# Decoder with mixture of experts: the third stage's software pipeline split in four parts instead of three

**Profile.** The page is one execution under the profiler, slowest core; times in us unless marked ns, Lnnn a source line. Parts: engine busy times, 40 slices in busy tenths (PEclk is TensorE's granted clock), DMA queues, the critical chain, the costliest instruction groups (busy, mean ns, idle before and its releaser), DMA issues.

```text
span 4511.8 us, 65511 instructions
## 1 busy us (share of the span) xinstructions
PE 3775.0 (84%) x23808; PEld 2987.3 (66%) x23808; DVE 2363.7 (52%) x5172; ACT 1389.0 (31%) x2643; POOL 723.1 (16%) x598
## 2 busy tenths in 40 slices
PE   5777777776689998998899687777759999999998
PEld 3555555564566676666667455555548888888887
DVE  4554455453365556556555434454455555555556
ACT  1333232232234323433333222222223333333332
POOL 0000000000111111111111000000013333333333
PEclk8888888888788998999899776776669999999999
DMA  3112212203665766576566111011030000000001
GB/s 96 28 28 46 46 37 46 46 17 121 130 177 144 151 182 179 137 162 180 161 145 170 58 45 38 29 48 34 15 104 11 14 10 10 14 10 12 12 10 38
DMA packets 155527, 332.32 MB, mean 74 GB/s; under 512 B 21290, under 2 KB 67370, under 8 KB 147250
## 3 DMA queue, kind: packets, MB, share of 16 engines
q1 hardware_dynamic: 155442, 331.19, 28.6%
HBM read 259.28 MB, written 71.86 MB: 73 GB/s over the span
## 4 chain that ended last, share of the span: by engine, by line
issue 48%; PE 38%; DVE 6%; POOL 5%; ACT 2%; DMA 1%; SPq 1%; POOLq 0%; DVEq 0%; ACTq 0%
PE PS L2170 16%; PE PS L2181 8%; PE PS L1530 2%; PE PS L1653 1%; PE PS L1633 1%; POOL rstd L455 1%; PE PS L1628 1%; PE PS L419 1%; PE PS L1535 1%; POOL xb L1333 1%; POOL xb L1325 1%; POOL q_low L1316 1%; POOL k_low L1316 1%; PE PS L1136 1%; PE PS L1512 1%
## 5 line engine op out<-in xcount | busy, mean ns | idle before, releaser
L386 DVE TENSOR_REDUCE neg_max<-PS 128x4 f32<-128x1024 f32 (+1 forms) x384 | 432.0, 1132 | 265.4 <-PE PS L210 262.7
L359 ACT ACTIVATE prob<-PS 128x512 f32<-128x512 f32 (+1 forms) x768 | 389.9, 560 | 352.5 <-PE PS L238 351.6
L2252 DVE SCALAR_TENSOR_TENSOR acc<-PS,route,acc 128x256 f32<-128x256 f32 x1088 | 451.4, 477 | 51.3 <-PE PS L2181 47.0
L455 POOL TENSOR_TENSOR rstd<-var_eps,minus_half 128x2 f32<-128x2 f32 (+1 forms) x128 | 95.8, 748 | 2329.9 <-DVE var_eps L442 2329.9
L2301 POOL TENSOR_TENSOR h_low<-hidden_t,h_high 128x512 fp32r<-128x512 f32 x272 | 352.6, 1296 | 722.8 <-ACT h_high L2218 722.8
L2170 PE MATMUL PS<-x_high,w_high 128*128 128x512 f32 x1088 | 427.8, 393 | 26.5 <-DVEq L2288 26.5
L2170 PE MATMUL PS<-x_low,w_high 128*128 128x512 f32 x1088 | 427.3, 393 | 0.0
L2170 PE MATMUL PS<-x_high,w_low 128*128 128x512 f32 x1088 | 423.9, 390 | 0.0
L2243 DVE TENSOR_TENSOR hidden_t<-silu_g,PS 128x512 f32<-128x512 f32 x272 | 187.3, 689 | 426.1 <-ACT silu_g L2216 426.1
L2216 ACT ACTIVATE silu_g<-PS 128x512 f32<-128x512 f32 x272 | 162.8, 598 | 546.8 <-PE PS L2170 546.8
L2181 PE MATMUL PS<-w_high,h_high 128*128 128x256 f32 x1088 | 307.2, 282 | 6.7 <-POOL h_low L2301 6.7
(11 more groups left out here) (330 smaller groups left out, 6974.5 us busy)
## 6 DMA issues: line engine op xcount, KB each, us to landing
w_down<-in_f_down SPq DMA_DIRECT2D x32, 1408.0 KB, 9.7
w_up<-in_f_up SPq DMA_DIRECT2D x32, 1028.0 KB, 11.2
w_qkv<-in_f_qkv SPq DMA_DIRECT2D x32, 898.0 KB, 13.0
stacked_k<-scratch_k_high SPq DMA_DIRECT2D x96, 256.0 KB, 14.9
w_out<-in_f_out SPq DMA_DIRECT2D x32, 640.0 KB, 15.2
stacked_q<-scratch_q_high SPq DMA_DIRECT2D x64, 256.0 KB, 8.0
w_expert<-in_experts SPq DMA_DIRECT2D x34, 384.0 KB, 3.0
stacked_k<-scratch_k_low SPq DMA_DIRECT2D x48, 256.0 KB, 21.0
```

The costliest lines, as they stand in the source:

```text
L359: act.activation(prob[:, n % PROBS, :, 0:win], src, ACT.Exp, scale=scale).then_inc(a["exp"].sem, 1)
L386: dve.tensor_reduce(neg_max[:, h:h + 2, :].rearrange("p h q -> p (h q)"), src, AX.X, ALU.max, negate=True).then_inc(a["max"].sem, 1)
L2252: last = dve.scalar_tensor_tensor(out=acc[:, tile, :], in0=PS[:, 4 + 2 * (n % 2) + t // 2, (t % 2) * DIM:(t % 2 + 1) * DIM], scalar=route4 ...
```

**Timings so far.**

| | us |
|---|---|
| median of 3 runs | 4509.24 (4504.56 to 4521.37) |
| profiled execution, its own time | 4513.74 |
| its span | 4511.8 |
| TensorE busy (matmul) | 3775.0, 84% |
| VectorE busy | 2363.7, 52% |
| ScalarE busy | 1389.0, 31% |
| GpSimd busy | 723.1, 16% |

**Task.**

```python
# first part: causal attention with one head, then the norm
q, k, v = jnp.split(x @ W_qkv, 3, axis=-1)
attn = softmax(where(causal, -inf, q @ k.T / 16))
x = _layernorm(x + attn @ v)

# second part: mLSTM-like mixing of x (queries) with ctx (keys, values), 4 heads of 64
ig, fg = gates of concat([x, ctx, ctx]);  log_fg = log_sigmoid(fg);  cs = cumsum(log_fg)
log_D = where(lower triangle, cs - cs.T, -inf) + ig.T
max_log_D = max(log_D);  D = exp(log_D - max_log_D)
C = (qh @ kh.T / sqrt(64)) * D
h = (C / (max(abs(sum(C)), exp(-max_log_D)) + eps)) @ vh
h = per-head normalised h * outnorm_scale
x = _layernorm(x + h)

# third part: logits = x @ gate_w.T -> sigmoid, best 2 of 4 groups, best 8 experts, weights
```

**Modification.** The pipeline gets four parts: with `step` from -1, the projections, scores, maxima and exponentials of pass `step + 1` (`ahead`), the rest of the attention and the gates of pass `step` (`first`), the mixing of pass `step - 1` (`mixed`), and of pass `step - 2` (`behind`) the second half of the mixing's last norm, the turned result, the logits and the expert choice. A step begins with the turned probabilities and ends with the exponentials of the next pass. `mix_values` is split, so that a tile is turned (`mix_turn`) some helpers before it is multiplied. `choose_experts` is split in two and stands behind the gates' chain on VectorE instead of ahead of `forget_gates`. The three projections and their copies go by halves (one PSUM bank each), and `cumulate` does its six matmuls as two. SyncE's waits are split by tensor (x, turned context, context), and its stores stand in another order. In the diff below, `...` stands for lines that are the same or are taken out; the lists that are taken out are those of the functions shown above.

```diff
+def parts3(step):
+
+    return tuple(0 <= step + 1 - n < PAIRS for n in range(4))
...
 def turn_result(it):
         pe.wait_ge(*three["x5"](it, 2))
...
+        if it + 2 < PAIRS:
+            pe.wait_ge(*three["sourceT"](it + 2, 1))
+        else:
+            pe.wait_ge(*three["lexp"](it - 1, 1))
...
 def project(it, part):
         if part == 0:
             pe.wait_ge(*in3t(it, 16))
...
+            if it >= 3:
+                pe.wait_ge(*three["lexp"](it - 3, 1))
+            elif it >= 1:
+                pe.wait_ge(*three["sourceT"](it - 1, 1))
+        for n in range(2):
+            if part:
+                pe.wait_ge(*three[("q", "k")[part - 1]](it, n + 1))
+            if part < 2:
                 blk = 2 * part + n
                 for ki in range(KT):
                     last = pe.matmul(PS[:, n, :], aw[:, ki, blk * P:(blk + 1) * P], xT[:, ki, :],
                                      start=(ki == 0), stop=(ki == 1))
...
+            else:
+                for t in range(2 * n, 2 * n + 2):
+                    for ki in range(KT):
+                        last = pe.matmul(PS[:, n, (t % 2) * DIM:(t % 2 + 1) * DIM], xT[:, ki, tokens(t)],
+                                         aw[:, ki, 2 * DIM:3 * DIM], start=(ki == 0), stop=(ki == 1))
+            last.then_inc(three[("qp", "kp", "vp")[part]].sem, 1)
     def scores(it):
...
         for t in range(TILES):
             s, w = t // 2, width(t)
+            if t % 2 == 0:
+                pe.wait_ge(*three["v"](it, s + 1))
             bank, cols = score_place(t)
...
 def cumulate(it):
         pe.wait_ge(*three["logf"](it, 1))
...
+        pe.matmul(PS[:, 1, 0:TILES * NH], upto[:, :], log_f[:, :, :].rearrange("p t h -> p (t h)"),
+                  start=True, stop=False)
+        second = PS[:, 1, 0:TILES * NH].rearrange("p (s t h) -> p s t h", s=2, t=2)[:, :, 1, :]
+        last = pe.matmul(second, ones[:, :], log_f[:, :, :].rearrange("p (s t) h -> p s t h", t=2)[:, :, 0, :],
+                         start=False, stop=True)
         last.then_inc(three["cum"].sem, 1)
...
+    def mix_turn(it, t):
+
         pe.wait_ge(*three["C"](it, t + 1))
         for slot in range(NH):
             bank, col = d_place(t, slot)
...
                 last = pe.transpose(PS[:, bank, col + kt * P:col + (kt + 1) * P],
                                     Cm[:, t % 2, slot, kt * P:(kt + 1) * P], identity[:, :])
         last.then_inc(three["Cturned"].sem, 1)
+
+    def mix_values(it, t):
+
+        s = t // 2
+        if t == 0:
+            pe.wait_ge(*in3c(it, 16))
         pe.wait_ge(*three["CT"](it, t + 1))
         for slot, h in enumerate(SLOT_HEADS):
             for kt in range(t % 2 + 1):
...
                                  c3[it % 2][:, 2 * s + kt, h * DH:(h + 1) * DH], start=(kt == 0), stop=(kt == t % 2))
         last.then_inc(three["h"].sem, 1)
...
+    for step in range(-1, PAIRS + 2):
+        ahead, first, mixed, behind = parts3(step)
+        if mixed:
+            mix_scores(step - 1, 0)
+        if first:
+            turn_prob(step)
+        if mixed:
+            mix_scores(step - 1, 1)
+            mix_turn(step - 1, 0)
+        if first:
+            attend(step)
+        if mixed:
+            mix_values(step - 1, 0)
+        if first:
+            context_gates(step)
+        if mixed:
+            mix_scores(step - 1, 2)
+        if first:
+            turn_attended(step)
+        if mixed:
+            mix_turn(step - 1, 1)
+        if first:
+            own_gates(step)
+        if mixed:
+            mix_turn(step - 1, 2)
+            mix_values(step - 1, 1)
+            mix_values(step - 1, 2)
+        if first:
+            cumulate(step)
+        if mixed:
+            mix_scores(step - 1, 3)
+        if first:
+            turn_source(step)
         if behind:
...
+            turn_result(step - 2)
+            result_logits(step - 2)
+        if mixed:
+            mix_turn(step - 1, 3)
         if ahead:
...
+            project(step + 1, 0)
+        if mixed:
+            mix_values(step - 1, 3)
         if ahead:
...
+            project(step + 1, 1)
+            project(step + 1, 2)
+            scores(step + 1)
...
     def projected(it, part):
...
+        for n in range(2):
+            act.wait_ge(*three[("qp", "kp", "vp")[part]](it, n + 1))
+            if part == 2:
+                act.activation(av[:, 2 * n:2 * n + 2, :], PS[:, n, :].rearrange("p (t f) -> p t f", t=2), ACT.Copy)\
+                    .then_inc(three["v"].sem, 1)
+            else:
+                act.activation((qT, kT)[part][:, n, :], PS[:, n, :], ACT.Copy,
+                               scale=(float(DIM) ** -0.5, 1.0)[part]).then_inc(three[("q", "k")[part]].sem, 1)
     def prob_exp(it):
...
         act.wait_ge(*three["hc"](it, s + 1))
         act.activation(hsq[:, pair, :], hm[:, pair, :], ACT.Square).then_inc(three["hsq"].sem, 1)
...
+    for step in range(-1, PAIRS + 2):
+        ahead, first, mixed, behind = parts3(step)
+        if first:
+            prob_turned(step)
+        if mixed:
+            mix_exp(step - 1, 0)
+            mix_turned(step - 1, 0)
+            mix_exp(step - 1, 1)
+            mix_out(step - 1, 0)
+            mix_exp(step - 1, 2)
+        if first:
+            turned_attended(step)
+        if mixed:
+            mix_turned(step - 1, 1)
+        if first:
+            log_forget(step)
+        if mixed:
+            mix_turned(step - 1, 2)
+            mix_out(step - 1, 1)
+            lower_limit(step - 1, 0)
+            mix_out(step - 1, 2)
+        if first:
+            turned_source(step)
+        if mixed:
+            mix_exp(step - 1, 3)
+            squares(step - 1, 0)
         if behind:
...
+            turned_result(step - 2)
+            logit_exp3(step - 2)
+        if mixed:
+            mix_turned(step - 1, 3)
         if ahead:
...
+            projected(step + 1, 0)
+        if mixed:
+            mix_out(step - 1, 3)
+            lower_limit(step - 1, 1)
         if ahead:
...
+            projected(step + 1, 1)
+            projected(step + 1, 2)
+        if mixed:
+            squares(step - 1, 1)
         if ahead:
...
+            prob_exp(step + 1)
...
+    def choose_groups(it):
         dve.wait_ge(*three["lexp"](it, 1))
         chained(dve.tensor_scalar(score[:, :, :], score[:, :, :], 1.0, None, ALU.add))
...
         for t in range(TILES):
             last = dve.max(group_top[:, t, :], group10[:, t, :])
         chained(last)
+
+    def choose_experts(it):
+
         chained(dve.tensor_copy(group_want[:, :, 0:2], group_top[:, :, 0:2]))
         for t in range(TILES):
             last = dve.match_replace(group_hit[:, t, :], group_want[:, t, :], group10[:, t, :], -FAR)
...
                 dve.wait_ge(*three["x5turned"](it - 1, 1))
         dve_normalise(dve, y, rr, 2, 2 * s).then_inc(three["x5"].sem, 1)
...
+    for step in range(-1, PAIRS + 2):
         restart(dve, dve_chain)
...
+        ahead, first, mixed, behind = parts3(step)
+        if mixed:
+            mix_max(step - 1, 0)
+        if behind:
+            add_mixed(step - 2, 1)
+        if mixed:
+            mix_c(step - 1, 0)
+            mix_max(step - 1, 1)
+        if behind:
+            last_norm(step - 2, 1)
+        if first:
+            add_attended(step)
+        if mixed:
+            mix_c(step - 1, 1)
+            limits(step - 1, 0)
+        if first:
+            norm_attended(step)
+            add_context_gates(step)
+        if mixed:
+            mix_max(step - 1, 2)
+            mix_c(step - 1, 2)
+        if first:
+            forget_gates(step)
+            log_gates(step)
+        if mixed:
+            normaliser(step - 1, 0)
+        if first:
+            sources(step)
+        if mixed:
+            mix_max(step - 1, 3)
+            head_var(step - 1, 0)
+            mix_c(step - 1, 3)
+            limits(step - 1, 1)
+            add_mixed(step - 1, 0)
+            last_norm(step - 1, 0)
+        if behind:
+            choose_groups(step - 2)
+        if mixed:
+            normaliser(step - 1, 1)
+        if behind:
+            choose_experts(step - 2)
         if ahead:
...
+            score_max(step + 1)
+        if mixed:
+            head_var(step - 1, 1)
...
         var = hvar[:, 2 * s * NH:(2 * s + 2) * NH]
         pool.tensor_tensor(var, var, minus_half[:, 0:2 * NH], ALU.pow).then_inc(three["hrstd"].sem, 1)
...
+    for step in range(PAIRS + 2):
+        _, first, mixed, behind = parts3(step)
+        if behind:
+            pool_rstd(pool, step - 2, three["var"], three["rstd"], 2, 2, 2)
+        if first:
+            pool_rstd(pool, step, three["first_var"], three["first_rstd"], own=first_stats)
+        if mixed:
+            head_rstd(step - 1, 0)
+            pool_rstd(pool, step - 1, three["var"], three["rstd"], 1, 2, 0)
+            head_rstd(step - 1, 1)
```

(150 more changed lines are left out.)

27 lines of the change are left out of this document (3 added, 24 removed).

**Effect.** Faster: a run takes 3.3% less time than it did.

| | before | after |
|---|---|---|
| median | 4512.48 us (4504.56 to 4521.37, 4 runs) | 4367.42 us (4365.89 to 4371.22, 4 runs) |
| ratio, 95% interval | | 0.9674 (0.9654 to 0.9695) |
| span of the profiled execution | 4511.8 us | 4366.1 us |

The account below looks back on a forecast made before the run. The prediction took in-order list order and TensorE's clock to bound the third stage: 62.7 + 8 = 71 us, 67.5 with partial clock recovery, gaining 18.7 us in 7 iterations, 131 us; 4380 us, range 4325 to 4450.

Parts of the forecast that it names:

- What bounds the stage: Third stage: no engine full (TensorE 62.7 of 86.2 us); the order of the in-order lists together with TensorE's clock bounds it.
- The expert choice off the chain: VectorE near an iteration's end: about 8.2 us of expert choice stand ahead of the gates; the change takes them out.
- Mixing work in the waits: TensorE in the gates' chain: matmuls of the mixing go into the waits for log_f and the norm, 10.0 + 3.4 us.
- Turning ahead: TensorE in the mixing: turning tiles earlier should hide about half of the 5.3 us of waits for CT.
- the term for time without a matmul: TensorE in a third-stage iteration: some 8 of the 23.5 us without a matmul would be left.
- Halved projections: Third stage: the change adds no arithmetic, only more and smaller copies; no gain was given for them.
- The clock: TensorE in the third stage: clock recovers in part, 67.5 us an iteration, between 71 (old pattern) and 60 (slow stretches ended).
- the hole costs twice: Iteration's end: TensorE works 3.8 of 15.4 us, and its clock stays at 0.50 through the next, busy 18.8 us.
- The sum: Third stage: a gain of 18.7 us in each of 7 iterations, 131 us in all, 4509 - 131 = 4378, or 4380.
- The count of 7: Third stage: 7 iterations were taken to have all parts, each gaining 18.7 us.
- The ends: Third stage's fill and drain: they were to stay about as long as before.

**Why the prediction was right in its size, and which of its steps were off.**

**The main cause.** The new order fills TensorE's holes in the third stage. In six whole periods TensorE was without a matmul for 127.2 us before and for 18.3 us after, at the same mean granted clock of 0.71, while its busy time fell only from 395.1 to 377.8 us. Over the whole stage, which is 151 us shorter, 131 us are time without a matmul and 21 us busy time, and 18.3 of these 21 are the six matmuls of `cumulate` made into two (27.4 us before, 9.1 after). A period went from 87.0 to 66.0 us, and the kernel from 4512 to 4367 us (ratio 0.9674, interval 0.9654 to 0.9695). The holes were filled in four ways, each with a run of its own below: the expert choice moved alone in the kernel before gained 50 us, and the changed kernel lost 32, 43 and 19 us with the mixing's work out of the gates' chain, with the turns late, and with whole projections.

**What bounds the stage (right).** The prediction said that no engine was full, and that the in-order lists made TensorE wait for the gates' chain. Before, the waits for log_f made 54.4 us in six periods, those for CT 32.0, and those of `turn_attended` for the gates and the norm 17.3. After, log_f and the gates are gone from the list, and CT has 0.2 us.

**The expert choice off the chain (right).** It stood 8 us long ahead of `forget_gates`, whose input was ready 6 us earlier. The Trainium skill, in "TensorE: Matmul & The Clock Gate", section "Architectural detail: the array is 16× 32×32, not 1× 128×128", says that ScalarE and VectorE are strict first-in first-out queues; the trace agrees, with 6.0 us from the end of `own_gates` (2963.9) to the start of the gates' addition (2969.89). With this one call moved in the kernel before, and nothing else, it took 4466.3 us, 50 us less, and the wait for log_f fell from 67.0 to 32.2 us in the stage; the rest of the 50 us is mostly TensorE's busy time, at a mean clock of 0.74 instead of 0.71. The new order takes a second piece out of the same chain, which the prediction did not name: in the kernel before, `add_mixed` of the mixing stands on VectorE between `forget_gates` and `log_gates`, and log_f starts at 2973.74, 1.7 us after ScalarE has made its input (2972.07).

**Mixing work in the waits (right).** With the mixing's helpers taken out of the gates' chain again, but the choice left late, the kernel took 4399.9 us, 32.5 more. The waits for log_f, source and yT grew by 32.5 us too, but that the two agree is partly chance: TensorE's time without a matmul grew by 27.5 us in the stage and its busy time by 9.8.

**Turning ahead (right in kind, too low in size).** The prediction gave it half of the 5.3 us of waits for CT a step. It took away nearly all of them. The wait for CT is 3.2 us in the changed kernel's stage, where it was 41.2. With each turn put back next to its multiplication the kernel took 4410.6 us, 43 more; the wait for CT was 29.5 us again, and the waits for xnT, which a turn covers, grew by 8 us. So the term for time without a matmul was too large: 8 us a step in the prediction, 3.1 measured.

**Halved projections (passed over).** The prediction counted them as more copies. The second and third projection stand back to back in the new order, and with whole ones the kernel took 4386.4 us, 19 more, for 20 us of new waits for ScalarE's copies.

**The clock (wrong).** The prediction said that the hole costs twice, and that with it gone TensorE's clock would recover in part: a step of 71 us at the old clock pattern, 60 with a full clock, 67.5 as the forecast. With the whole change in place it did not recover. It is 0.71 in six periods in both kernels. This mean is taken over idle time as well. Some matmuls ran faster, as those of the value projection (466 ns in the mean before, 379 after, in the last five periods), and some slower, above all the turns of the mixing, of which two tiles' now stand where the hole was. The same 120 matmuls, before and after:

```profile
L1647 PE MATMUL PS<-identity,Cm 128*128 128x128 f32 x120 | 18.2, 292 | 0.0
```

```profile
L1663 PE MATMUL PS<-identity,Cm 128*128 128x128 f32 x120 | 28.2, 401 | 1.7 <-DVE Cm L1996 1.7
```

In these periods TensorE's busy time fell by 9.7 us, and `cumulate` alone accounts for 11.5, so all other work took 1.8 us more, and the clock gave nothing back in sum. In the kernel before the clock is 0.50 (1.2 GHz) from the end of `context_gates` to the second half of the next first projection, 44 us, with the hole in it. The next fence is of the kernel before: the last stretch at 2.4 GHz, which is `context_gates`, then the wait for the norm, and the hole.

```profile
2950.10:2953.90 3.80, 3.74 (x32) 3.65 (x32) 3.63 (x15) 0.00 (x0) 1.14 (x1) 0.99 0.75 229
2953.90:2957.20 3.30, 0.00 (x0) 0.01 (x1) 3.08 (x9) 0.00 (x0) 0.00 (x0) 0.50 0.01 4
...
2964.00:2974.00 10.00, 0.03 (x1) 0.04 (x1) 9.09 (x54) 1.71 (x3) 0.09 (x1) 0.50 0.05 8
```

In the changed kernel, `context_gates` is followed by the mixing's scores without a break, and the clock goes down all the same, while TensorE is busy all the time:

```profile
2994.80:2998.50 3.70, 3.62 (x33) 3.62 (x33) 3.56 (x12) 0.36 (x1) 1.01 (x1) 1.00 0.50 142
2998.50:3000.50 2.00, 2.00 (x10) 1.33 (x9) 1.93 (x6) 0.00 (x0) 0.00 (x0) 0.62 0.00 0
3000.50:3003.00 2.50, 2.44 (x9) 1.90 (x9) 0.56 (x3) 0.00 (x0) 0.00 (x0) 0.50 0.00 0
```

The Trainium skill, in "TensorE: Matmul & The Clock Gate", section "What's actually happening", has the chip set this clock by how busy the engine has been recently, with activity releasing the throttle. By that, six periods that are busy 95% of the time instead of 76% should have had a higher clock. The trace does not agree if busy is read as having a matmul in flight: 0.71 and 0.71. Nor did the clock follow the waits in other runs. With the expert choice alone moved in the kernel before, part of the hole went and the mean rose to 0.74; but with whole projections in the changed kernel, which bring back 20 us of waits, it was 0.74 too, above the 0.71 of the changed kernel. What TensorE did in that time seems to matter more. With the matmuls of the gates and logits computed turned, 8 of 512 columns instead of 32 of 8 or 32 columns a step, the changed kernel was granted 0.87 and took 4316.3 us, though TensorE was idle for longer (28.9 us in six periods instead of 18.3). Only 4 of the 50.6 us of busy time saved in the last five periods are in the gates and logits themselves; the rest is other work at the higher clock. Whether it was the columns or the fewer weight loads stays open, and this kernel computes other numbers. What first brings the clock down behind `context_gates` is not settled either: with three quarters of that helper left out, which also changes the numbers computed, the mean clock was 0.70 (4365.6 us).

**The sum.** 18.7 us a step were forecast and 21.0 measured; 7 such steps were 131 us in the forecast. Two errors went against each other: 5 us a step too much was left for waits, and 3.5 us net were taken off for a clock that gave nothing. `cumulate`, 2.3 us a step, was not in the sum at all. The count of 7 was off too: the lists have all parts in 6 iterations before and in 5 steps after. The ends did not stay as they were, either. The first of the seven periods became 30.6 us shorter, and the stage's drain, from the last `rstd_a` to the last logits, takes about 113 us instead of 104. So it is in part luck that the forecast of 4380 us came within 13 us of the measured time. The four runs that move one part of the change each come to 50, 32, 43 and 19 us, 144 in all, close to the 145 of the whole. That they add up so well is no law: the first was made in the kernel before, the others are taken from the changed one, and `cumulate`'s two matmuls, which had no run of their own, should have a share of the 145.

**What to carry to other kernels.**

In a hand-ordered pipeline with a nearly full engine, read each of that engine's waits in one period and ask which ready work of another pass could stand there. Here four kinds of it were worth 19 to 50 us each, and the largest was a piece of another engine's list that stood ahead of what this engine waited for. When two orders are compared, check the engine's busy time and its clock apart from its idle time, and do not book a clock gain for a filled hole before a trace shows it. Leaving out work behind which a chain of about the same length runs gains nothing: with a quarter of `context_gates` TensorE worked 19 us less in the stage, and that was worth no time that could be measured.

**What was not expected of the hardware.**

TensorE's granted clock went from 1.00 to 0.50 within 2.5 us behind `context_gates`, though the engine was busy throughout. From there to the middle of the next first projection, 35.5 us of which TensorE works 33.5, it has a mean of 0.57; in the kernel before the stretch is 44.1 us, of which it works 27.8, at 0.50. In both kernels the mean of a period is 0.71, at busy shares of 76% and 95%; with the wide gates and logits it is 0.87, at a busy share of 92%. The two stretches:

```profile
2998.50:3034.00 35.50, 33.50 (x141) 25.61 (x141) 19.90 (x63) 13.11 (x26) 2.33 (x2) 0.57 0.09 30
```

```profile
2953.90:2998.00 44.10, 27.83 (x100) 20.70 (x101) 19.95 (x89) 9.26 (x19) 2.33 (x2) 0.50 0.08 26
```

The first is of the changed kernel, the second of the kernel before.
